# VectorE's order of work on h: three differences, then the low part

### What is the reference?

```python
x = x + _L0_conv_ref(_gn(x), W, b)                    # grouped 3x3, output reordered
x = x + _L1_conv_ref(_gn(x), ...)

# _L1_conv_ref
out = relu(_bn(_conv1x1(x, conv1_w, conv1_b), ...))   # 512 -> 128 channels; this is h
offset = _conv3x3(out, off_w, off_b)                  # 18 offsets for each pixel
out = _deform_conv3x3(out, offset, dconv_w, dconv_b)  # 9 taps, bilinear samples of h
out = _bn(out, ...)
out = relu(_bn(_conv1x1(out, conv2_w, conv2_b), ...)) # 128 -> 512 channels
```

### What was edited?

VectorE first waits for both halves of h, makes the differences dx, dy and dxy, and only then waits for the high part and makes the low part. The four instructions are the same.

```diff
                 def differences():
-                    dve.wait_ge(h_high, count(1, nxt, 1))
-                    nc.vector.tensor_tensor(h_split[:, 1, :], h_sb[:, :], h_split[:, 0, :], ALU.subtract)\
-                      .then_inc(h_low, 1)
+                    dve.wait_ge(h_done, count(2, nxt, 2))
                     dve.wait_ge(tile_done, count(TILES, nxt, 0))
                     nc.vector.tensor_tensor(dx, h_sb[:, 1:NDX + 1], h_sb[:, 0:NDX], ALU.subtract)\
                       .then_inc(diff_done, 1)
                     nc.vector.tensor_tensor(dy, h_sb[:, PITCH:PITCH + ROWS], h_sb[:, 0:ROWS], ALU.subtract)\
                       .then_inc(diff_done, 1)
                     dve.wait_ge(diff_done, count(3, nxt, 1))
                     nc.vector.tensor_tensor(dxy, dx[:, PITCH:PITCH + ROWS], dx[:, 0:ROWS], ALU.subtract)\
                       .then_inc(diff_done, 1)
+                    dve.wait_ge(h_high, count(1, nxt, 1))
+                    nc.vector.tensor_tensor(h_split[:, 1, :], h_sb[:, :], h_split[:, 0, :], ALU.subtract)\
+                      .then_inc(h_low, 1)
```

### What did one profiled run look like?

One profiled execution on the slowest core, in us unless ns is written; L12 is line 12 of the kernel. 1 busy time (PEld: TensorE's weight loads), 2 busy tenths in 40 slices (PEclk: granted clock), 3 DMA queues, 4 the chain that ended last, 5 costly groups with the idle time before them and its releaser, 6 DMA issues.

```text
span 1780.3 us, 31909 instructions
## 1 busy us (share of the span) xinstructions
PE 1623.2 (91%) x10144; PEld 922.4 (52%) x10144; DVE 1399.9 (79%) x3450; ACT 964.5 (54%) x1475; POOL 1187.4 (67%) x1159
## 2 busy tenths in 40 slices
PE   2899999999999999999999999999999999997654
PEld 0555564555556465555646555564655556563221
DVE  4357789788888979888897978888797888877664
ACT  4664656565564656556555556656565654533212
POOL 0007777776767677677767767677776767677774
PEclk9999999999999999999999999999999999998768
DMA  7017677878787788778788777878788777777875
GB/s 227 1 49 232 203 245 255 272 233 276 210 275 237 256 261 258 245 214 284 221 261 261 257 247 219 283 216 267 244 262 259 246 257 213 227 231 221 263 223 165
DMA packets 142451, 412.93 MB, mean 232 GB/s; under 512 B 24518, under 2 KB 25030, under 8 KB 142150
## 3 DMA queue, kind: packets, MB, share of 16 engines
q0 software_dynamic: 92160, 302.06, 56.7%
q1 hardware_dynamic: 49814, 106.27, 16.0%
q10 hardware_dynamic: 304, 2.44, 0.6%
HBM read 339.37 MB, written 71.30 MB: 231 GB/s over the span
## 4 chain that ended last, share of the span: by engine, by line
PE 48%; DVE 19%; issue 12%; POOL 11%; ACT 6%; DMA 2%; DVEq 0%; ACTq 0%; POOLq 0%
PE bank L735 17%; POOL sb_rows L316 11%; PE bank L749 8%; PE bank L717 7%; DVE sb_rows L533 6%; DVE sb_split L574 4%; DVE sb_val L541 4%; PE bank L802 4%; PE bank L708 3%; PE bank L824 3%; PE bank L724 3%; ACT sb_split L392 3%; PE bank L767 2%; DVE sb_raw L589 1%; DVE sb_diff L634 1%
## 5 line engine op out<-in xcount | busy, mean ns | idle before, releaser
L316 POOL DMA_INDIRECT sb_rows<-table,sb_ridx x1152 | 1185.3, 1029 | 553.8 <-issue 454.4
L533 DVE SCALAR_TENSOR_TENSOR sb_rows<-sb_rows,sb_frac 128x256 f32<-128x256 f32 x1152 | 492.3, 479 | 106.7 <-DMA sb_rows<-table,sb_ridx 101.9
L735 PE MATMUL bank<-sb_split,sb_wg 128*128 128x512 f16 x2304 | 551.9, 385 | 17.2 <-issue 8.5
L735 PEld LDWEIGHTS bank<-sb_split,sb_wg 128*128 128x128 f16 x2304 | 219.1, 98 | 300.6 <-issue 70.9
L541 DVE SCALAR_TENSOR_TENSOR sb_val<-sb_rows,sb_frac 128x128 f32<-128x128 f32 x1152 | 328.7, 347 | 15.4 <-PE bank L708 0.2
L717 PE MATMUL bank<-sb_valT,sb_wd 128*128 128x512 f32 x576 | 322.3, 643 | 0.0
L364 ACT ACTIVATE sb_conv_sb<-bank,sb_bias 128x512 f32<-128x512 f32 x256 | 173.6, 684 | 263.5 <-PE bank L735 222.9
L346 ACT ACTIVATE sb_valT<-bank 128x512 f32<-128x512 f32 x288 | 170.9, 593 | 268.1 <-PE bank L708 267.8
L749 PE MATMUL bank<-sb_fold_sb,sb_conv_sb 128*64 128x64 f32 x4096 | 261.3, 281 | 1.7 <-ACT sb_conv_sb L364 1.6
L749 PEld LDWEIGHTS bank<-sb_fold_sb,sb_conv_sb 128*64 128x64 f32 x4096 | 244.0, 207 | 31.1 <-issue 27.9
L708 PE MATMUL bank<-sb_eye_sb,sb_val 128*128 128x128 f32 x1152 | 182.3, 282 | 67.6 <-DVE sb_val L541 53.3
(11 more groups left out here) (76 smaller groups left out, 1012.4 us busy)
## 6 DMA issues: line engine op xcount, KB each, us to landing
table<-sb_table_sb SPq DMA_DIRECT2D x144, 256.0 KB, 4.1
sb_xs<-x SPq DMA_DIRECT2D x64, 512.0 KB, 10.1
out<-sb_res SPq DMA_DIRECT2D x128, 256.0 KB, 4.0
sb_rows<-table,sb_ridx POOLq DMA_INDIRECT x1152, 4.0
sb_rows<-w_group ACTq DMA_DIRECT2D x2, 1152.0 KB, 13.9
sb_wd<-w_def SPq DMA_DIRECT2D x1, 576.0 KB
sb_w<-w_in SPq DMA_DIRECT2D x1, 256.0 KB
sb_w<-w_out SPq DMA_DIRECT2D x1, 256.0 KB
```

Of the source, the lines that this page charges most:

```text
L316: pool.indirect_dma_start(out=rows[:, (c % RING) * PER + i, :], out_offset=None, in_=tables[u % 2], in_offset=bass.IndirectOffsetOnAxis(ap ...
L533: op = nc.vector.scalar_tensor_tensor(r[:, 0:2 * CH], r[:, 2 * CH:4 * CH], frac[:, parity, half * PER + i, k, 0:1], r[:, 0:2 * CH], ALU.mu ...
L735: op = nc.tensor.matmul(pair_ps[half][:, :], wg[:, g, k, :], plane(split1[:, g, :], ky + half * HROWS, kx, HROWS), start=k == 0, stop=k == ...
```

### What were the times without the change?

| | before |
|---|---|
| time, median of 3 (lowest to highest) | 1784.15 us (1783.03 to 1786.91) |
| profiled execution, its own time | 1782.21 us |
| its span in the profile | 1780.3 us |
| TensorE busy | 1623.2 us (91%) |
| VectorE busy | 1399.9 us (79%) |
| ScalarE busy | 964.5 us (54%) |
| GpSimd busy | 1187.4 us (67%) |
| mean granted TensorE clock | 0.974 |

### Faster or slower?

Run time went down by 0.74%.

| | before | changed |
|---|---|---|
| time, median of 4 each (lowest to highest) | 1785.34 us (1783.03 to 1786.91) | 1771.54 us (1770.76 to 1773.96) |
| ratio to before, 95% interval | | 0.9926 [0.9909, 0.9943] |
| profiled execution: its own time / its span, first to last instruction | 1782.21 / 1780.3 us | 1773.96 / 1772.1 us |
| TensorE busy | 1623.2 us | 1620.6 us |
| VectorE busy | 1399.9 us | 1399.7 us |

By the ratio's interval the change saves 10 to 16 us, by the medians 13.8 us.

A forecast was written before the change was run, and what follows sets the result against it. The prediction took VectorE to set TensorE's pace through the wait for the third difference. About 13 images at 1.38 us give 18 us, less 2 us: 1784 - 16 = 1768 us, range 1762 to 1777 us.

The forecast's parts named there:

- the place: TensorE's wait for the third difference before the table transposes, 1.97 us per image, whose end was to come 1.38 us earlier.
- Dropping the wait for the high part from the front: On VectorE, claimed to bring nothing: the high part is long finished when VectorE gets there; the order counts.
- The low part is early enough for its reader: Low part was to end at 1026.8 us, its first reader, the low-part products, to start at 1029.8: 3 us left.
- about 13 images, 13 x 1.38 = 18 us: TensorE's table transposes start 1.38 us earlier per image; the first two and last two images run at the gathers' pace.
- 2 us off where VectorE does not follow: Deduction from the 18 us because VectorE's interpolations, waiting for gathers in places, may not follow TensorE everywhere.
- VectorE's next interpolation did not move: On VectorE, claimed that its total work and the start of its next interpolation stay as before.
- its strongest way to the other side: Earlier table stores collide with gathers, the 1.38 us return as VectorE waits, plus 0.3 us per image: 1789 us; slower 0.03.

### Why the change made the kernel faster, and less so than the wait it cut

The prediction was that the kernel gets 16 us faster, to 1768 us. It measured 1771.54 us against 1785.34, a ratio of 0.9926 [0.9909, 0.9943], or 13.8 us. The direction, the place and the range of 1762 to 1777 us held. The sum did not hold term by term: two errors of opposite sign nearly cancelled, and that the forecast came so close is in part luck.

**The main cause** is that the third difference, dxy, ends 1.3 us earlier, and TensorE stands idle for it ahead of the table's first transposes. Its waits for dxy fell from 31.6 to 10.0 us in total, 1.9 to 0.6 us an image. With the low part put between dy and dxy, so that dxy ends as late as before while everything else follows the change, the kernel took 1786.27 us, a ratio of 1.0003 [0.9988, 1.0018]: no gain.

**Dropping the wait for the high part from the front brings nothing that shows in the steady stretch**, as the prediction said. With the changed order and the old wait kept in front, the kernel took 1775.25 us, a ratio of 0.9938 [0.9914, 0.9962], with the same waits for dxy and the same period of 101.3 us in the trace.

**The low part is early enough for its reader**, as predicted. In one image of the changed kernel it ended at 1019.65 us, and the low-part products started at 1021.14. The prediction left 3 us between them and there were 1.5, as its distance came from an image at half clock (below).

**The step that failed is the term "about 13 images, 13 x 1.38 = 18 us", with 2 us off where VectorE does not follow.** In mid-kernel the usual period (from one dxy to the next) fell by 0.56 us, from 101.92 to 101.36, so 13 images bring 7 us, and not 18, nor the 16 that the prediction kept of them. By this term alone the kernel would have come to 1777 or 1778 us, the slow edge of the range. The 2 us had no row behind them. VectorE's next interpolation did not move, as the prediction itself stated, and its values are what TensorE transposes soon after. Before, in an image at full clock, they ended at 927.60 us and were transposed from 928.20, a slack of 0.6 us. TensorE came 1.3 us earlier, used up the 0.6 and waits 0.7 us for the values. From 300 to 1500 us, with 12 images, its wait for dxy fell from 22.2 to 5.8 us and its wait for the values rose from 0.2 to 7.5. With the low part left out of the changed kernel this wait fell to 0.9 us in the same stretch, the period became 100.54 us and the time 1760.31 us, 11.2 us less than the changed kernel. The gathers, on which the prediction put what VectorE would lose, do not limit it there. Nor did its strongest way to the other side come, that earlier table stores would hold up the gathers: VectorE's waits for gathered rows were 101.9 us in total before and 100.8 after. VectorE works in order, so the change is a trade between two things that TensorE waits for: the low part stands in front of dxy or in front of the interpolation. The Trainium skill, "PSUM — Partial Sum Buffer", section "Engine vs sequencer instructions", says that VectorE's queue is strict FIFO; the trace agrees, as the interpolation starts at 1019.58 us, where the low part ends (1019.65).

**The part that the prediction did not have is TensorE's clock.** Behind the idle 1.9 us the granted clock fell to 0.50, the lower level of 1.2 GHz, in 3 of 13 mid-kernel images of before and in 5 of 13 with the low part between dy and dxy. Each fall made its period 1.7 us longer (103.62 against 101.92). With waits of 0.7 us or less there was none in 13 images, in each of the three traces with dxy early. That the wait is the cause was tried apart from the order of VectorE: with ten unneeded products in the wait of the old order, the falls were gone from the trace as well, at an idle stretch of 0.8 us in most images, and the kernel took 1781.94 us, a ratio of 0.9981 [0.9966, 0.9997]. The Trainium skill, "Advanced Engine Details and Errata", section "Clock Domains", says that on trn2 the array's clock is gated to 1.2 GHz when idle; the row at 0.50 behind the idle stretch agrees with it. But about the same idle stretch left the clock at full speed in 10 of the 13 images.

**The sum in the two traces.** From the dxy of the second image to that of the second to last the changed kernel gained 12.75 us: 13 x 0.56 = 7 us by shorter periods, 3 x 1.7 = 5 us by falls that no longer happen, and under 1 us elsewhere. The dxy of the second image comes 2.1 us earlier too, 1.3 of it only because dxy now stands in front of the low part. Not all of this lead is left after the last two images: the last gather is issued 12.65 us earlier. The medians differ by 13.8 us, and the uncertainty of the ratio, 3 us each way, covers the rest. How the gain divides in the other executions is not known, since the number of falls varies from one to the next.

**How the reading went wrong.** The rows that the prediction quoted, around 1025 us, lie in an image in which the clock fell: the products behind the table's transposes take 1.92 us there and 1.02 us in the image before. Read there, TensorE needs 5.0 us from its first table transpose to the transposes of the values (1026.81 to 1031.79), and 2.3 us of slack lie between the values' end and those transposes. At full clock, one image earlier, it is 3.3 us and 0.6.

### What carries over to other kernels?

When a wait of the limiting engine is cut, follow it to its next wait on the same producer and read the slack there; beyond that slack the gain is given back, and moving work behind one result puts it in front of another. Look at the granted clock of the very image that the rows are taken from, and take another if it is below 1.00. An idle stretch can cost more than its own length: behind one of 1.9 us on TensorE the lower clock took 1.7 us more in some images.

### What did the runs show of the hardware that was not expected?

A stretch of 1.9 us without a product, in an engine that is 97% busy, was followed by the lower clock in 3 of 13 and 5 of 13 images, for about 1.7 us lost each. Waits of at most 0.9 us at the same place were not, in 52 images of four traces. Why some images were hit and others with the same idle time were not is left open. In the tail, where TensorE mostly waits, the clock in the last products differed between the traces of before and of the changed kernel, which made up most of the 4.4 us by which the latter's tail was longer. The tail took 20.4, 22.7 and 23.6 us in the three traces with dxy late and 24.8, 25.4 and 26.3 in the three with dxy early, and whether that is chance is open.
